# The first MLP's first hidden blocks issued ahead of the second segment's output projection

## What was changed

- The LayerNorm of the first segment moves to the end of that segment's projections, so it runs while the second segment's last units are weighed.
- The MLP's list now begins with the first segment's two turns and the second segment's root; hidden block 0 comes ahead of the second segment's projections y0 and y1, block 1 ahead of y2 and y3, block 2 ahead of that segment's LayerNorm. For this, w_out, uT and three small tiles are kept outside the memory that the MLP's tiles take.
- The squares of hidden blocks, which GpSimd added in a running total before one set of 1-column matmuls for each segment, are now summed by TensorE: 4 matmuls (fp32, 128 columns) for each hidden block in a PSUM bank of their own, and one transpose on VectorE for each segment. The inverse deviation of the second segment's first LayerNorm moves from VectorE's reciprocal to GpSimd's power.
- The two memsets of the stacks on GpSimd are gone. The 16 spare rows of each half of a stack (three of the constant 32768, thirteen of zero) come from DRAM: four transfers, two of 256 KB and two of 128 KB, in place of two of 48 KB.

```diff
     def outputs(s):
-        yield [("ln", s - 1)] * (s > 0) + [("root", s)]
+        yield [("root", s)]
         for i in range(0, GRP, 2):
             yield [("y", s, i)]
-            yield [("y", s, i + 1), ("add", s, i)]
+            yield [("y", s, i + 1), ("add", s, i)] + [("ln", s)] * (s + 1 < SEGS and i + 2 == GRP)
...
     steps += pending + [("meansq", SEGS - 1)]
-    for piece in outputs(SEGS - 1):
-        steps += piece
-    return steps + quant
+    return steps + quant, list(outputs(SEGS - 1))
...
+            L.w_out = sb("w_out", [P, KB, D], F32)
+            L.uT = sb("uT", [P, SEGS, KB, T], F32)
+            L.msq = sb("msq", [P, P], F32)
+            L.root = sb("root0", [P, 2, GRP], F32)
+            L.inv = sb("inv", [P, 2, GRP], F32)
...
-        ROOT_ON_POOL = LN_FIRST[1]
+        ROOT_ON_POOL = (SEGS - 1, LN_FIRST[1])
...
+        def linear_weighed(engine):
+            engine.wait_ge("o_gated", KB * SEGS)
+            engine.wait_ge("m_sum", SEGS)
+            engine.wait_ge("tq_eps", 2)
+            engine.wait_ge("tq_done", QUANTS[0])
+            engine.wait_ge("kv_set", NT - 2)
+            engine.wait_ge("const_rest_in", 16)
...
         def mlp_steps():
-            steps = [("turn", 0, 0), ("turn", 0, 2), ("ln_before",)]
+            steps = [("turn", 0, 0), ("turn", 0, 2), *lin_last[0]]
+            last = [lin_last[1] + lin_last[2], lin_last[3] + lin_last[4], [("ln_before",)]]
             early = [rot_early[:len(rot_early) // 2], rot_early[len(rot_early) // 2:]]
             for m in range(BLOCKS + LAG):
                 if m < BLOCKS:
                     steps.append(("expand", m))
+                if last:
+                    steps += last.pop(0)
                 if GRP <= m < GRP + MB:
                     steps.append(("scale", m - GRP))
                 if 0 <= m - 1 < BLOCKS:
                     steps.append(("square", m - 1))
                 if 0 <= m - 2 < BLOCKS:
-                    steps.append(("split", m - 2))
+                    steps += [("split", m - 2), ("mean", m - 2)] + [("mean_turn", (m - 2) // MB)] * ((m - 2) % MB == MB - 1)
                 g, hb = divmod(m, MB)
                 if g + 1 < SEGS and hb in (3, 5):
                     steps.append(("turn", g + 1, hb - 3))
...
-                elif kind == "inverse":
-                    g, = a
-                    pe.wait_ge("mh_total", mlp_total(g * MB + MB - 1))
-                    out = mlp_take(pe, "inverse", g)
-                    for n in range(GRP):
-                        m = e.matmul(out[:, n:n + 1], M.total[:, g, n * P:(n + 1) * P], const[:, C_MEAN_MLP:C_MEAN_MLP + 1],
-                                     start=True, stop=True, skip_group_check=True)
-                    m.then_inc(signals["mi_sum"], 1)
+                elif kind == "mean":
+                    b, = a
+                    g, hb = divmod(b, MB)
+                    pe.wait_ge("mh_sq_act", b + 1)
+                    if hb == 0:
+                        pe.wait_ge("mi_turn", g)
+                        pe.wait_ge("y_added", NT)
+                    for j in range(P // HP):
+                        tokens = M.square[:, b % HRING, :].rearrange("p (n j t) -> p n j t", j=P // HP, t=HP)[:, :, j, :]
+                        m = e.matmul(bank[MEAN_BANK][j * HP:(j + 1) * HP, 0:P], const[:, C_MEAN:C_MEAN + HP], tokens, start=hb == 0, stop=hb == MB - 1, skip_group_check=True)
+                    m.then_inc(signals["mh_mean"], 1)
...
-                    if hb == 0:
-                        out = M.total[:, g, :]
-                    else:
-                        act.wait_ge("mh_total", mlp_total(b - HRING) if b >= HRING else 0)
-                        out = M.square[:, b % HRING, :]
-                    e.activation(out, h, ACT.Square).then_inc(signals["mh_sq_act"], 1)
+                    act.wait_ge("mh_mean", b - HRING + 1)
+                    e.activation(M.square[:, b % HRING, :], h, ACT.Square).then_inc(signals["mh_sq_act"], 1)
...
+                elif kind == "mean_turn":
+                    g, = a
+                    dve.wait_ge("mh_mean", MB * (g + 1))
+                    e.transpose(M.msq[:, g, :], bank[MEAN_BANK][:, 0:P]).then_inc(signals["mi_turn"], 1)
...
-            for stack in (A.q_stack[:, :, :, :], A.k_stack[:, :, :, :]):
-                e.memset(stack.bitcast(F32), 0.0).then_inc(signals["stack_zero"], 1)
             for kind, *a in mlp_order.steps:
                 rotary_pool(pool, kind, *a)
-                if kind == "ln":
+                if kind == "ln_before":
+                    linear_over(pool)
+                    ln_root_pool(pool, SEGS - 1)
+                elif kind == "ln":
                     g, = a
                     ln_root_pool(pool, LN_FIRST[1] + g)
                 elif kind == "inverse" and a[0] < SEGS - 1:
                     g, = a
                     pool.wait_ge("mi_root", g + 1)
                     e.tensor_tensor(M.inv[:, g, :], M.root[:, g, :], power[:, :], ALU.pow).then_inc(signals["mi_inv"], 1)
-                elif kind == "split":
-                    b, = a
-                    g, hb = divmod(b, MB)
-                    if hb:
-                        pool.wait_ge(*mlp_squared(b))
-                        if hb == 1:
-                            pool.wait_ge(*mlp_squared(b - 1))
-                        else:
-                            pool.wait_ge("mh_total", mlp_total(b - 1))
-                        e.tensor_tensor(M.total[:, g, :], M.total[:, g, :], M.square[:, b % HRING, :], ALU.add).then_inc(signals["mh_total"], 1)
...
-            sp.wait_ge("stack_zero", 2)
             for odd in range(2):
-                e.dma_start(A.k_stack[odd * QK_AT:odd * QK_AT + MROWS].rearrange("c u h t -> c (u h t)"), rows_d).then_inc(signals["rows_in"], 16)
+                rest = slice(odd * QK_AT + SHIFT_AT, (odd + 1) * QK_AT)
+                e.dma_start(A.k_stack[rest].rearrange("c u h t -> c (u h t)"), rows_d[0:QK_REST]).then_inc(signals["rows_in"], 16)
+                e.dma_start(A.q_stack[rest].rearrange("c u h t -> c (u h t)"), rows_d[QK_REST:, 0:NU * 2 * OWN]).then_inc(signals["rows_in"], 16)
...
-        "rows": np.full((MROWS, NU * 2 * S), SHIFT_ONE, np.float16),
+        "rows": np.tile((np.arange(2 * QK_REST)[:, None] < MROWS) * np.float16(SHIFT_ONE), (1, NU * 2 * S)),
```

More of the change, by code:

```diff
@@ L40 @@
 QK_PARTS = 2
-QK_ROWS = MROWS + len(QK_PAIRS) * HD
 QK_AT = 64
+SHIFT_AT = len(QK_PAIRS) * HD
+QK_REST = QK_AT - SHIFT_AT
 QK_BOUND = 2.0 ** 15
@@ L107 @@
     "mx_turn": "two tiles turned", "mx_hi": "their first part", "mx_lo": "their second part", "mh_sum": "products of a hidden block", "mh_gate": "Silu of its gate", "mh_dve": "hidden block",
-    "mh_hi": "its first part", "mh_lo": "its second part", "mh_sq_act": "its square, on ACT", "mh_total": "squares added", "mi_sum": "mean squares", "mi_root": "roots", "mi_inv": "inverse roots",
+    "mh_hi": "its first part", "mh_lo": "its second part", "mh_sq_act": "its square, on ACT", "mh_mean": "mean squares of the blocks so far", "mi_turn": "mean squares turned to tokens", "mi_sum": "mean squares of the last MLP", "mi_root": "roots", "mi_inv": "inverse roots",
     "my_sum": "output projection of a tile", "my_added": "x plus it",
@@ L117 @@
     "rq_cos": "times cosines", "rq_sin": "halves exchanged, times sines", "rq_rot": "rotated", "rq_turn": "rotated tile turned", "rq_hi": "its first part", "rq_lo": "its second part",
-    "ra_part": "parts in DRAM", "stack_zero": "memsets of the stacks", "at_stack0": "stacks of the first keys loaded", "at_stack1": "of the queries", "at_stack2": "of the last keys",
+    "ra_part": "parts in DRAM", "at_stack0": "stacks of the first keys loaded", "at_stack1": "of the queries", "at_stack2": "of the last keys",
     "own_part": "first half of the sequence times its pick", "own_other": "second half times its pick", "own_set": "the core's own tiles",
@@ L324, in program @@
             L = Tiles()
+            L.w_out = sb("w_out", [P, KB, D], F32)
[3 more added lines that the diff above has]
+            L.inv = sb("inv", [P, 2, GRP], F32)
             L.xT = sb("xT", [P, 2, KB, T], F32)
             L.w_qkvu = sb("w_qkvu", [P, KB, 4 * D], F32)
-            L.w_out = sb("w_out", [P, KB, D], F32)
             L.neg_rows = sb("neg_rows", [P, H], F32)
@@ L338, in program @@
             L.v_pad = sb("v_pad", [P, 2, GRP, H, HP], F32)
-            L.uT = sb("uT", [P, SEGS, KB, T], F32)
             L.k_dec = sb("k_dec", [P, 2, GRP, D], F32)
@@ L345, in program @@
             L.square = sb("square", [P, KB, T], F32)
-            L.msq = sb("msq", [P, P], F32)
-            L.root = sb("root0", [P, 2, GRP], F32)
-            L.inv = sb("inv", [P, 2, GRP], F32)
             L.tq = ternary_tiles(sb, QUANT_SLOTS[0], True)
@@ L401, in program @@
                 M.square = sb("square_h", [P, 4, T], F32)
-                M.total = sb("total", [P, SEGS, T], F32)
+                M.msq = sb("msq0", [P, SEGS, P], F32)
```

(93 more changed lines are left out.)

## What the kernel has to compute

```python
# first attention: 1024 tokens of 256, 16 heads, decaying linear attention in blocks
o = o * rsqrt(mean(o * o) + EPS)
x = layernorm(x + (u * o) @ W_out.T)
# first MLP, weights ternary by groups of 64
gate, up = split(x @ wq_gu.T)            # 2 x 1024 columns
h = silu(gate) * up
x = layernorm(x + (h * rsqrt(mean(h * h) + eps)) @ wq_p.T)
# second attention: softmax with rotary embedding and biases; second MLP: relu squared
```

## Where the time went without the edit

| what | value |
|---|---|
| time, median of 3 | 310.97 us |
| profiled execution | 308.51 us, span 306.7 us (slowest core) |
| PE busy | 242.8 us (79%) |
| DVE busy | 202.9 us (66%) |
| ACT busy | 165.7 us (54%) |
| POOL busy | 83.6 us (27%), of it 20.3 us in 14 additions of squares (L1332) |
| 115 to 125 us | PE 9.37, DVE 8.77, POOL 5.91 us busy; granted clock 1.00 |
| 125 to 135 us | PE 5.80, DVE 9.32, POOL 5.02 us busy; granted clock 0.83 |
| 135 to 145 us | PE 10.00, DVE 9.49, POOL 3.97 us busy; granted clock 1.00 |
| 145 to 155 us | PE 10.00, DVE 9.72, POOL 4.30 us busy; granted clock 1.00 |

### Profiler output for the unedited kernel

One profiled execution on the slowest core, in us unless ns is written; L12 is line 12 of the kernel. 1 busy time (PEld: TensorE's weight loads), 2 busy tenths in 40 slices (PEclk: granted clock), 3 DMA queues, 4 the chain that ended last, 5 costly groups with the idle time before them and its releaser, 6 DMA issues.

```text
span 306.7 us, 4406 instructions; the slowest of 8 cores (301.9 to 306.7 us)
## 1 busy us (share of the span) xinstructions
PE 242.8 (79%) x1624; PEld 125.3 (41%) x1624; DVE 202.9 (66%) x393; ACT 165.7 (54%) x272; POOL 83.6 (27%) x79
## 2 busy tenths in 40 slices
PE   0697999864986879499969989269889999668980
PEld 0244544552543634147648668111111221343540
DVE  2312788998998798989995887505465653355656
ACT  4736344631520159565453464177989999506860
POOL 4030521014000064536453366500532415000000
PEclk9999999997796999979989999758999999976996
DMA  6952452000000062000000337752013000000001
GB/s 155 216 191 68 95 148 68 3 0 2 0 2 0 2 125 94 0 2 0 3 0 1 82 125 158 139 127 27 19 49 72 0 2 1 0 0 2 1 2 68
DMA packets 10228, 15.73 MB, mean 51 GB/s; under 512 B 1110, under 2 KB 7254, under 8 KB 10198
## 3 DMA queue, kind: packets, MB, share of 16 engines
q1 hardware_dynamic: 10204, 15.42, 20.5%
HBM read 13.32 MB, written 2.10 MB: 50 GB/s over the span
## 4 chain that ended last, share of the span: by engine, by line
PE 42%; DVE 24%; issue 12%; ACT 12%; DMA 6%; SPq 2%; POOL 1%; DVEq 0%; ACTq 0%; POOLq 0%
PE psum L681 8%; ACT prob L1917 7%; PE psum L1116 4%; DVE scored L869 3%; PE psum L1896 3%; PE psum L1376 3%; DMA w_qkvu<-in_w_qkvu 3%; PE psum L712 2%; PE psum L1578 2%; PE psum L1391 2%; PE psum L1588 2%; PE psum L1860 2%; PE psum L1143 2%; PE psum L731 2%; DMA k_stack<-key_parts 2%
## 5 line engine op out<-in xcount | busy, mean ns | idle before, releaser
L1917 ACT ACTIVATE prob<-psum 128x1024 f32<-128x1024 f32 x64 | 59.1, 1204 | 8.3 <-PE psum L1886 8.3
L1896 PE MATMUL psum<-prob,v_all 128*32 128x512 f32 x256 | 36.1, 629 | 1.4 <-DVE tq_scale L542 1.4
L1116 PE MATMUL psum<-xT,w_first 128*128 128x512 f16 x128 | 31.0, 395 | 2.3 <-ACT xT L1158 1.0
L681 PE MATMUL psum<-xT,w_qkvu 128*128 128x512 f32 x48 | 23.8, 650 | 10.4 <-DMA w_qkvu<-in_w_qkvu 10.4
L1886 PE MATMUL psum<-q_stack,k_stack 64*128 64x512 f16 x128 | 24.0, 413 | 8.4 <-DMA q_stack<-query_parts 5.6
L1332 POOL TENSOR_TENSOR total<-total,square_h 128x512 f32<-128x512 f32 x14 | 20.3, 1450 | 19.6 <-ACT square_h L1179 19.2
L1886 PEld LDWEIGHTS psum<-q_stack,k_stack 64*128 64x128 f16 x128 | 5.7, 95 | 41.9 <-ACT prob L1917 33.6
L542 DVE TENSOR_SCALAR tq_scale<-psum 128x512 bf16<-128x512 f32 x8 | 5.5, 691 | 26.1 <-PE psum L528 26.1
L869 DVE TENSOR_TENSOR scored<-psum,decay 128x1024 f32<-128x1024 f32 x16 | 19.5, 1218 | 4.1 <-PE psum L712 3.7
L584 POOL TENSOR_TENSOR tq_diff<-tq_mag,tq_raw 128x1024 f32<-128x1024 bf16 x4 | 8.6, 2150 | 43.4 <-DVE tq_mag L568 43.4
L522 ACT ACTIVATE tq_scale<-psum 128x512 bf16<-128x512 f32 x12 | 7.2, 597 | 23.8 <-PE psum L528 23.8
(11 more groups left out here) (205 smaller groups left out, 493.1 us busy)
## 6 DMA issues: line engine op xcount, KB each, us to landing
tq_raw<-in_w_gu SPq DMA_DIRECT2D x4, 512.0 KB, 14.7
tq_raw<-in_w_proj SPq DMA_DIRECT2D x4, 512.0 KB, 4.4
k_stack<-key_parts SPq DMA_DIRECT2D x12, 128.0 KB, 3.8
xT<-in_xT SPq DMA_DIRECT2D x2, 512.0 KB, 9.7
w_qkvu<-in_w_qkvu SPq DMA_DIRECT2D x2, 512.0 KB, 9.1
x<-in_x SPq DMA_DIRECT2D x1, 1024.0 KB, 11.4
tq_raw<-in_w_fc SPq DMA_DIRECT2D x2, 512.0 KB, 6.8
key_parts<-parts SPq DMA_DIRECT2D x4, 256.0 KB, 4.5
```

The costliest lines, as they stand in the source:

```text
L681: m = e.matmul(out, L.w_qkvu[:, k, col:col + P], L.xT[:, s % 2, k, :], start=k == 0, stop=k == KB - 1, skip_group_check=True)
L1116: m = e.matmul(out, M.w_in[:, k, col:col + P], M.xT[:, g, part, k, :], start=first, stop=last, skip_group_check=True)
L1896: m = e.matmul(out_bank(n)[j * HP:(j + 1) * HP, :], v_all[:, kb, u * HU + j, :], A.prob[:, n % 3 * 2 + j // 2, j % 2 * N:(j % 2 + 1) * N], ...
L1917: e.activation(A.prob[:, buf, :], pairs[k % 3][:, :], ACT.Exp, scale=SCORE_SCALE).then_inc(signals["a_exp"], 1)
```

## A guess before measuring

Bounds: TensorE waiting on VectorE chains before the MLP, VectorE in its first half, TensorE from 135 to 155 us. Gains 1.5 + 1 + 5 + 1.5 less 5.5 made 3.5 us: 307.5 us, range 303.5 to 310.5 us.

## Timing with the edit

New time over old: 1.0243, so slower.

The kernel takes 318.42 us (median of 4 runs, 317.79 to 319.94), against 311.37 us of the kernel before on the same occasions (310.56 to 312.42). The ratio is 1.0243, with a 95% interval of 1.0191 to 1.0294. (In some executions, of any kernel here, the cores of one die ran at a lower clock than the others; medians are of all runs, ratios only of the others.) The change costs about 7 us where a gain of 3.5 us was forecast.

What follows compares the result with a forecast made beforehand.

Steps and rivals of the forecast that it cites:

- the weights come some 3 us later, which VectorE should absorb: Second attention's weight loads: expected about 3 us later, with VectorE absorbing the delay; nothing charged in the sum.
- off the path: Constant rows loaded from memory in place of the memsets: claimed to be off the path, with no cost in the sum.
- the way to a slower kernel: Weights land behind more traffic, VectorE stalls 4 us in scaling steps, TensorE waits and slows: 313 us; slower given 0.10.
- The head: Last mean squares to first expansions: the turn starts right behind the mean squares, projections only move, idle time saved: 1.5 us.
- Memsets and additions on GpSimd: LayerNorm tiles and MLP splits on VectorE speed up: TensorE's wait before hidden block 2 goes, 1 us; additions spare VectorE 4 us.
- The 5 us that TensorE was to get back: MLP, ahead of the bound on the scores: 5 of 6 us back from a 4.20 us wait and slow matmuls behind.
- The small matmuls: Sums of squares on TensorE in the MLP: sixteen blocks cost 6.8 us, less 0.9 us for old sums; 5.5 us counted.
- 1.5 us at the LayerNorm behind the MLP and at the old sums: LayerNorm behind the MLP, slowed by an addition, gives 1 us; the old wait for sums gives another 0.5 us.

## Review

### Why the prediction was wrong

**Main cause of the measured outcome.** SyncE issues the second attention's weights behind the last addition of the first attention's output projection. The change put two hidden blocks ahead of those additions and added 768 KB of constant rows to the same queue, where there had been 96 KB. On one core w_qkv, the last and largest of these weights, was issued at 122.15 us, not 110.4 us, and took 10.5 us to land, not 7.6 us; VectorE stood idle 5.47 us for it, TensorE behind it 2.80 us and 2.14 us, and its granted clock was 0.66 in the next 10 us. With the weights loaded early and nothing else undone the kernel took 310.2 us, ratio 1.003, where the change as made has 1.024.

**The step that failed: "the weights come some 3 us later, which VectorE should absorb."** The size missed. The landing was 14.7 us later on that core (132.64 us against 118.0 us, issue plus time to landing): the issue hangs on the last addition, which now follows two expansions and four projections on TensorE, and the rows' transfers were put down as off the path because nobody waits for them, though they share the DMA engines with something that is waited for. Held back until the weights had landed, they let w_qkv land in 6.2 us on that core, and the kernel took 313.4 us, ratio 1.015. VectorE would have absorbed 3 us: in the kernel before the load was there 3.6 us before VectorE began on it, at 121.58 us. It now came to that step at 127.2 us, 5.6 us later, and the load 14.7 us later, which leaves the 5.5 us of idle time. The relief of VectorE adds to the wait: with the squares added by GpSimd again it came to that step at 130.4 us and waited 2.1 us, though the kernel was no faster for it (ratio 1.027). The sum charged nothing for this; the way to a slower kernel named this very mechanism, at 313 us, with a 4 us stall, and was given a chance of 0.10.

**The head: 1.5 us of gain forecast, a loss measured.** The head is the stretch from the first attention's last mean squares to the MLP's first expansion. The turns (transposes of four token tiles, in two steps) were expected to follow the mean squares at once and together. The change left one bank in the turns' ring, and the second turn waited for VectorE's copy of the first though it writes another bank: 1.59 us idle ahead of it. From the mean-square matmul to the first expansion it took 5.7 us without the projections, where the kernel before took 7.1 us with 4.0 us of them. Those 4.0 us still had to be done, so the head took 2.6 us more. The first eight expansion matmuls then took 3.60 us at a granted clock of 0.66, where in the kernel before, at 1.00, eighteen took 4.06 us. With the loads early and this wait taken away as well the kernel took 307.6 us, ratio 0.993, where early weights alone gave 1.003: about 3 us for one condition. Even then the head took 3.6 us, against 3.1 us before without its projections, and its first eight matmuls 3.67 us, so the 1.5 us did not come; in the kernel before, 4.0 us of projections stood just ahead of the turns, and that their absence keeps the clock low is argued, not shown.

**Memsets and additions on GpSimd: the mechanism right, its gain spent elsewhere.** The splits on VectorE fell from 906 ns to 685 ns on average on one core, 3.5 us over 16, where 4 us were forecast; the four LayerNorm tiles from 4.26 us to 1.38 us. The groups of that core, the splits before and after and the small sums after:

```profile
L1289 DVE TENSOR_TENSOR hidden_parts<-hidden,hidden_parts 128x512 f16<-128x512 f32 x16 | 14.4, 906 | 0.0
L1318 DVE TENSOR_TENSOR hidden_parts<-hidden,hidden_parts 128x512 f16<-128x512 f32 x16 | 10.9, 685 | 0.0
L1157 PE MATMUL psum<-square_h,const 128*32 128x128 f32 x128 | 7.1, 292 | 1.3 <-DVE msq L1323 0.8 <-ACT square_h L1203 0.5
```

The 5 us that TensorE was to get back (a wait of 4.20 us for VectorE and slow matmuls behind it) did not show in the change as made, where waits of 2.80 us and 2.14 us stood in its place. With the loads early no idle time stood ahead of the head sums on that core. The Trainium skill, page "SBUF — State Buffer", section "Who interferes with whom", says that a VectorE instruction with two SBUF inputs contends with a GpSimd instruction that reads SBUF, and that one with at most one SBUF input outside the two-port modes doesn't. The traces agree: the split (up to 1.76 us, 0.68 us alone) and w_square (2.15 us, 1.22 us alone), with two inputs in SBUF, grow beside the additions, and the product of gate and PSUM stays at 741 to 743 ns on one core in all eight kernels. An order counts too: in the kernel before, w_square began 0.3 us ahead of an addition and kept its 1.22 us. The LayerNorm tiles have one input in SBUF and still slow down; by that rule they would run in a two-port mode, which no record here shows.

**The small matmuls: the size near, the balance wrong.** These are TensorE's sums of squares, in place of GpSimd's additions. They took 0.43 us each hidden block, mostly 0.35 to 0.36 us of it on the chain of waits, so 5.7 us over 16 against 6.8 us forecast. The old sums that they replace were two sets, 1.9 us in the kernel before, not the 0.9 us of the forecast. But all this was set off against 5 us of returned waits as if the two were even. With early weights the kernel took 310.2 us with TensorE's sums and 317.7 us with GpSimd's additions: together with what they spare VectorE they pay, 2.5 per cent in the new order. With the late load the same swap made no clear difference (1.024 against 1.027).

**The stage behind.** The head-sum matmul to the last projections took 33.6 us with early weights against 34.7 us before, 1.2 us less in spite of eleven small sums in it. So something was gained there, as forecast (1.5 us at the LayerNorm behind the MLP and at the old sums); no run parts these two from the faster splits. Mended in both places the kernel is 0.66 per cent (2 us) faster than before, with an interval of 0.3 to 1.0 per cent; the forecast 3.5 us (1.1 per cent) lie just beyond it even then.

### What to carry to other kernels

When steps are reordered, follow every queue that waits for a counter of the moved steps, the transfer queue first: a load whose issue hangs on "all of the last stage done" moves with the latest of them, while its reader may move by less (here 14.7 us against 5.6 us). A transfer that nobody waits for can still delay the one beside it, so issue the awaited one alone and the bulk behind it. And when an engine is relieved, ask what it will reach earlier, and whether that will be there.

### What the runs showed of the hardware

A load of 768 KB landed in 10.5 us on one core with four transfers of rows (768 KB in all) issued right behind it, and in 6.2 us with these held back (over eight cores 8.2 to 10.9 us and 5.5 to 7.9 us); rows issued behind a landed load took 5.5 us themselves and not 11.3 us.

TensorE can pay twice for a wait. On that core eight expansion matmuls took 3.60 us at a granted clock of 0.66 in their stretch, behind idle times of 1.01, 1.59 and 0.69 us, and 1.89 us in the stretch at 1.00, that is at 1.2 GHz and at 2.4 GHz. The eight behind the waits for w_qkv took 3.22 us. Closing the gap between the turns, with the loads early, did not lift the first eight (3.67 us), though the stretch as a whole rose to 0.83. With the loads early and GpSimd adding the squares, on one core 16 expansion matmuls behind a wait of 2.42 us took 3.62 us in one stretch at 1.00, on another core of the same execution 4.79 us behind the same wait, in a stretch at 0.83.

Four LayerNorm tiles on VectorE, 1.38 us alone, took 4.26 us beside memsets and 3.40 us beside additions of GpSimd.
